# Multi-head causal attention: later keys of the diagonal blocks cleared by GpSimd in the probabilities, in place of a mask added on TensorE

**Profile.** The page is one execution under the profiler, slowest core; times in us unless marked ns, Lnnn a source line. Parts: engine busy times, 40 slices in busy tenths (PEclk is TensorE's granted clock), DMA queues, the critical chain, the costliest instruction groups (busy, mean ns, idle before and its releaser), DMA issues. The chain is left out here.

```text
span 2082.3 us, 31401 instructions
## 1 busy us (share of the span) xinstructions
PE 1713.3 (82%) x10283; PEld 1182.9 (57%) x10284; DVE 1174.4 (56%) x2152; ACT 894.8 (43%) x1656; POOL 558.9 (27%) x395
## 2 busy tenths in 40 slices
PE   5989999999769997399999656799998999832794
PEld 3347777777558995399999433233333333412573
DVE  5457787878544445411111134787887888768413
ACT  2477776776123333344444123066564656410011
POOL 0009998999401110033333003000000000000241
PEclk9789999999889999599999878599999999965697
DMA  2005565656240000466666433400202020020354
GB/s 74 3 10 120 117 125 107 122 111 128 56 199 0 0 0 12 152 203 205 195 197 194 139 90 114 158 2 3 56 3 56 3 56 2 2 81 0 113 165 126
DMA packets 89284, 182.01 MB, mean 87 GB/s; under 512 B 12530, under 2 KB 50252, under 8 KB 83516
## 3 DMA queue, kind: packets, MB, share of 16 engines
q1 hardware_dynamic: 63372, 136.69, 20.6%
q0 software_dynamic: 25792, 43.79, 11.8%
HBM read 120.06 MB, written 31.03 MB: 73 GB/s over the span
## 5 line engine op out<-in xcount | busy, mean ns | idle before, releaser
L1933 DVE TENSOR_REDUCE heads_partial<-heads_round 128x1 f32<-128x401 f32 (+11 forms) x715 | 370.1, 576 | 83.7 <-PE heads_round L1835 45.3
L590 POOL TENSOR_TENSOR mamba_read<-mamba_state,mamba_c_all 128x1024 f32<-128x1024 f32 x128 | 323.8, 2741 | 158.7 <-DVE mamba_state L570 155.9
L1917 ACT ACTIVATE heads_probs<-heads_scores 128x1024 f32<-128x1024 f32 (+4 forms) x296 | 260.3, 918 | 209.6 <-PE heads_scores L1864 107.6
L570 DVE TENSOR_TENSOR_SCAN mamba_state<-mamba_decay,mamba_a_log,mamba_ring 128x512 f32<-128x512 f32 x192 | 230.9, 1262 | 59.2 <-ACT mamba_decay L533 31.5
L1835 PE MATMUL heads_round<-heads_k,heads_q 96*128 96x401 bf16 (+11 forms) x715 | 226.8, 359 | 24.7 <-DVEq L1948 17.6
L533 ACT ACTIVATE mamba_decay<-mamba_dt,mamba_rate 128x512 f32<-128x512 f32 x256 | 184.3, 720 | 105.6 <-DVE mamba_state L570 101.4
L477 PEld LDWEIGHTS mamba_ring<-mamba_diag_b,mamba_x 128*128 128x128 f32 x1536 | 180.0, 192 | 26.3 <-issue 22.0
L477 PE MATMUL mamba_ring<-mamba_diag_b,mamba_x 128*128 128x128 f32 x1536 | 181.2, 275 | 2.2 <-issue 2.2
L1835 PEld LDWEIGHTS heads_round<-heads_k,heads_q 96*128 96x128 bf16 x715 | 63.3, 98 | 210.5 <-DVE heads_partial L1933 150.3
L1864 PE MATMUL heads_scores<-heads_q,heads_k 99*128 99x512 bf16 (+4 forms) x592 | 170.6, 359 | 5.3 <-issue 5.3
L489 PE MATMUL mamba_y_ps<-mamba_read,ident 128*128 128x512 f32 x288 | 139.4, 607 | 32.8 <-POOL mamba_read L590 32.8
(11 more groups left out here) (443 smaller groups left out, 2759.9 us busy)
## 6 DMA issues: line engine op xcount, KB each, us to landing
route_W<-in_L_ffn_W_dram SPq DMA_DIRECT2D x39, 1024.0 KB
mamba_inner<-mamba_read POOLq DMA_DIRECT2D x56, 512.0 KB
mamba_c_all<-mamba_spread SPq DMA_DIRECT2D x64, 256.0 KB, 3.3
heads_q<-heads_q SPq DMA_DIRECT2D x20, 384.0 KB, 5.7
heads_k<-heads_k SPq DMA_DIRECT2D x20, 300.2 KB, 8.2
route_b<-in_L_ffn_b_dram SPq DMA_DIRECT2D x39, 128.0 KB, 3.1
choice_W<-in_L_ffn_W1T_dram SPq DMA_DIRECT2D x8, 512.0 KB, 3.7
choice_W<-in_L_ffn_W3T_dram SPq DMA_DIRECT2D x8, 512.0 KB, 4.6
```

The source lines that it names most:

```text
L570: nc.vector.tensor_tensor_scan(state[p % STATES][:, u % PAIR, :], decay[u % DECAYS][:], ring[:, slot_of_unit[u] % RING, :], carry[:, n, m: ...
L590: nc.gpsimd.tensor_tensor(read[p % READS][:], state[p % STATES][:], c_all[k % 2][:].unsqueeze(1).broadcast_to([P, PAIR, C]), ALU.mult).the ...
L1917: nc.scalar.activation(probs[u % 2][0:m, 2 * p:2 * p + 2, c:512], scores[p][0:m, :, c:512], ACT.Exp, scale=SCALE).then_inc(probs_ready, 1)
L1933: V.reduce_max(partial[:, j * GT + t, c:c + 1], source[:, 0:size], AX_X).then_inc(piece_done, 1)
```

**Timings so far.**

| | before |
|---|---|
| time, median of 3 runs (lowest to highest) | 2072.43 us (2070.48 to 2073.59) |
| profiled execution, its own time | 2083.99 us |
| span of the profiled execution | 2082.3 us |
| TensorE matmul busy over the span | 1713.3 us (82%) |
| VectorE busy over the span | 1174.4 us (56%) |
| ScalarE busy over the span | 894.8 us (43%) |
| GpSimd busy over the span | 558.9 us (27%) |
| mask matmuls of the scores (L1867) | 208, median 219 ns, from 1350.8 to 1789.5 us |
| row maxima on VectorE (L1933) | 715, 370.1 us |
| longest single work of GpSimd: product of 1024 f32 per partition (L590, another stage) | 128, mean 2741 ns |

**Reference program.**

```python
def _L1_xattn_ref(q, k, v, w_q, w_k, w_v, w_o):      # q: (1, 2048, 256), k = v: (1, 1601, 256)
    N_HEADS = 16
    D_HEAD = D_MODEL // N_HEADS                      # 16
    qh = jnp.einsum('btd,ed->bte', q, w_q).reshape(B, T, N_HEADS, D_HEAD).transpose(0, 2, 1, 3)
    kh = jnp.einsum('btd,ed->bte', k, w_k).reshape(B, Tk, N_HEADS, D_HEAD).transpose(0, 2, 1, 3)
    vh = jnp.einsum('btd,ed->bte', v, w_v).reshape(B, Tk, N_HEADS, D_HEAD).transpose(0, 2, 1, 3)
    scores = jnp.einsum('bhqd,bhkd->bhqk', qh, kh) / np.sqrt(D_HEAD).astype(jnp.float32)
    mask = jnp.triu(jnp.ones((T, Tk), dtype=bool), k=1)
    scores = jnp.where(mask[None, None], -jnp.inf, scores)
    attn = jax.nn.softmax(scores, axis=-1)
    out = jnp.einsum('bhqk,bhkd->bhqd', attn, vh)
    return jnp.einsum('btd,ed->bte', out.transpose(0, 2, 1, 3).reshape(B, T, D_MODEL), w_o)
```

**Modification.** TensorE no longer adds the mask to the scores of the diagonal blocks, so the exponentials of later keys are computed as they are. Once both exponentials of a diagonal unit are there, GpSimd sets the later keys to zero in the block of 128 queries for all four heads, in place, and the mix of that unit waits for it. GpSimd's loop is written out, with the copy of the next quad's values ahead of each quad's clears. The mask `laterT` is no longer made; the mask of the max pieces stays.

```diff
--- before.py
+++ after.py
@@ -1560,7 +1560,6 @@
         attended = keep("attended", [P, TILES, D])
         ident_b = keep("ident_b", [P, P], BF16)
         later = keep("later", [P, P], BF16)
-        laterT = keep("laterT", [P, P], BF16)
         w_o_loaded = outer.enter_context(nc.semaphore("heads_w_o_loaded"))
         masks_made = outer.enter_context(nc.semaphore("heads_masks_made"))
 
@@ -1624,15 +1623,12 @@
                 def _(pool):
                     nc.gpsimd.memset(ident_b[:], 0.0).then_inc(zeroed, 1)
                     nc.gpsimd.memset(later[:], 0.0).then_inc(zeroed, 1)
-                    nc.gpsimd.memset(laterT[:], 0.0).then_inc(zeroed, 1)
-                    pool.wait_ge(zeroed, 3)
+                    pool.wait_ge(zeroed, 2)
                     nc.gpsimd.affine_select(out=ident_b[:], in_=ident_b[:], compare_op=ALU.not_equal, fill=1.0, base=0,
                                             pattern=[[-1, P]], channel_multiplier=1).then_inc(masks_made, 1)
                     nc.gpsimd.affine_select(out=later[:], in_=later[:], compare_op=ALU.is_ge, fill=BIG, base=0,
                                             pattern=[[-1, P]], channel_multiplier=1).then_inc(masks_made, 1)
-                    nc.gpsimd.affine_select(out=laterT[:], in_=laterT[:], compare_op=ALU.is_ge, fill=BIG, base=0,
-                                            pattern=[[1, P]], channel_multiplier=-1).then_inc(masks_made, 1)
-                    pool.wait_ge(masks_made, 3)
+                    pool.wait_ge(masks_made, 2)
                     for h in range(2):
                         for j in range(QUAD):
                             nc.gpsimd.memset(keys[h][j][ROWS:ALL, :], 1.0).then_inc(ones_made, 1)
@@ -1710,6 +1706,8 @@
 
             units = [(g, k) for g in range(GROUPS) for k in range(min(KT, (g + 1) * GT))]
             U = len(units)
+            diagonal = [u for u, (g, k) in enumerate(units) if k >= g * GT]
+            later_cleared = sem("later_cleared")
 
             def pieces_of(t):
 
@@ -1811,11 +1809,21 @@
 
                     pool.wait_ge(values_loaded, 32)
                     pool.sem_inc(values_free, 2)
-                    with pool.Fori(0, QUADS // 2) as i:
-                        for h in range(2):
-                            pool.wait_ge(values_free, i * 2 + (h + 1))
-                            copy_values(i * 2 + h, h)
+                    copy_values(0, 0)
+                    for quad in range(QUADS):
+                        if quad + 1 < QUADS:
+                            pool.wait_ge(values_free, quad + 2)
+                            copy_values(quad + 1, (quad + 1) % 2)
+                        for u in diagonal:
+                            g, k = units[u]
+                            c = (k - g * GT) * P
+                            m = ksize[k]
+                            pool.wait_ge(probs_ready, quad * (2 * U) + (2 * u + 2 + 2))
+                            block_of = probs[u % 2][0:m, :, c:c + P]
+                            nc.gpsimd.affine_select(out=block_of, in_=block_of, compare_op=ALU.is_ge, fill=0.0, base=0,
+                                                    pattern=[[0, QUAD], [1, P]], channel_multiplier=-1).then_inc(later_cleared, 1)
                     pool.wait_ge(values_ready, 2 * QUADS)
+                    pool.wait_ge(later_cleared, QUADS * len(diagonal))
 
                 @block.tensor
                 def _(pe):
@@ -1839,7 +1847,7 @@
                                                         start=False, stop=True)
                         last.then_inc(piece_ready, 1)
 
-                    pe.wait_ge(masks_made, 3)
+                    pe.wait_ge(masks_made, 2)
                     pe.wait_ge(ones_made, 2 * QUAD + 4)
                     pe.wait_ge(stack_loaded[0], LOADS * 16)
                     for n, (kind, g, at, c) in enumerate(first):
@@ -1853,7 +1861,6 @@
                                     u, p = step[1:]
                                     g, k = units[u]
                                     c = max(0, (k - g * GT) * P)
-                                    diag = k >= g * GT
                                     m = ksize[k]
                                     if k == 0 and p == 0:
                                         pe.wait_ge(minus_loaded[g], quad * (QUAD * 16) + QUAD * 16)
@@ -1862,10 +1869,7 @@
                                     for e in range(2):
                                         j = p * 2 + e
                                         last = nc.tensor.matmul(scores[p][0:m, e, c:512], keys[h][j][:, k * P:k * P + m],
-                                                                queries[h][j][:, g * GS + c:(g + 1) * GS], start=True, stop=not diag)
-                                        if diag:
-                                            last = nc.tensor.matmul(scores[p][0:m, e, c:c + P], ident_b[:, 0:m], laterT[:],
-                                                                    start=False, stop=True)
+                                                                queries[h][j][:, g * GS + c:(g + 1) * GS], start=True, stop=True)
                                     last.then_inc(scores_ready, 1)
                                 elif step[0] == "mix":
                                     u = step[1]
@@ -1876,6 +1880,8 @@
                                     if u == 0:
                                         pe.wait_ge(values_ready, quad * 2 + 2)
                                     pe.wait_ge(probs_ready, quad * (2 * U) + (2 * u + 2 + 2))
+                                    if u in diagonal:
+                                        pe.wait_ge(later_cleared, quad * len(diagonal) + (diagonal.index(u) + 1))
                                     if k == 0:
                                         pe.wait_ge(mixed_kept, quad * GROUPS + (g + 1))
                                     for j in range(QUAD):
```

**Estimate beforehand.** It took TensorE's order of work to set the attention loop's pace, VectorE's row maxima close behind. About 9 us back from the masks less 3 us for the clear gave 6 us gained: 2066.5 us, 2058 to 2074 in 8 of 10 cases.

**Effect.** About level: a run takes 0.26% less time than it did.

| | before | after |
|---|---|---|
| median of 20 runs each (lowest to highest) | 2073.67 us (2067.95 to 2078.67) | 2068.24 us (2062.79 to 2074.82) |
| ratio after to before, 95% interval | | 0.9974 (0.9964 to 0.9985) |
| profiled execution, its own time | 2083.99 us | 2071.80 us |
| attention loop, from the first scores to the last mix, in the traces | 441.6 us | 441.4 us |

The changed kernel is 0.26% faster, 5.4 us. The two profiled executions do not show this by themselves. The one of before took longer than any of its 20 timed runs, and 9.3 of the 12.3 us between the spans lie ahead of the attention loop, in stages of which the change touches only the making of the mask (the first scores start at 1350.33 and at 1341.07 us). Inside the loop the two traces differ by 0.2 us only. What the change did has to be read from unit to unit.

The account below looks back on a forecast made before the run.

Parts of the forecast that it names:

- The price of a mask matmul: On TensorE: 208 pipelined mask matmuls at 0.06 us from start to start, not their 0.22 us duration, cost 12.5 us.
- About 9 us come back: In the diagonal units: of the 12.5 us that the masks cost TensorE, about 9 us would be gained.
- The reason given: In narrow diagonal units VectorE's maxima bind, their number per unit staying while scores and mixes shrink; so not all 12.5 us return.
- The clear shows 3 us: GpSimd's clear: about 0.5 us exposed in a quad's last unit, less in its first; 3 us in four quads.
- The 0.2 us for two handoffs: Around GpSimd's clear, between exponentials and mix: 0.2 us for two handoffs, beside 0.8 us for the clear itself.
- In a quad's first unit, where some more was forecast: First unit of each quad: the clear would show there too, by less than the last unit's about 0.5 us.
- Hidden elsewhere, as forecast: Inner diagonal units: about 1.5 us free between exponentials and mix once the masks are gone, so the clear is hidden.
- The feared case: GpSimd's strided f32 clear takes 2.74 us, showing 1.4 us in each of 52 mixes: some 2133 us; slower at all 0.11.

**Why the prediction was right, and which terms of its sum were off.**

It forecast 2066.5 us, 6 us faster, as 9 us of TensorE's time given back and 3 us taken by the clear. The kernel became 5.4 us faster (2073.67 to 2068.24 us, ratio 0.9974, interval 0.9964 to 0.9985).

- **The main cause is the 208 mask matmuls taken off TensorE.** With them taken out and nothing put in their place (a kernel that lacks the mask in the diagonal blocks) the time was 5.2 us under that of before; with them put back beside the new clear it was as before (ratio 1.0002, 0.9987 to 1.0016); with three more behind each it was 30.0 us longer, 0.048 us a piece. The mask that is no longer made ahead of the loop is not the cause: with it made again the changed kernel kept its gain (ratio 0.9963).
- **The price of a mask matmul was read rightly from start to start** (0.06 us), not from its duration (0.22 us). The Trainium skill, "TensorE: Matmul & The Clock Gate", section "Wait — 56ns, not 53.3ns?", gives 55.6 ns from start to start for 128 columns at 2.4 GHz; the trace of before agrees with 0.06 us.
- **"About 9 us come back" was too much.** A quad is four heads; a mix is where TensorE mixes the values of one unit, a group of 512 queries against 128 keys. From mix to mix the second quad gained 1.87 us, 7.5 us if all four quads are taken so, out of 12.5. The reason given, that VectorE's row maxima bind in the narrow diagonal units, holds where it was looked at: a wide unit gave back all of its masks (2.89 to 2.65 us), the narrowest of the second group nothing (2.08 to 2.07 us), and there VectorE took 13 maxima in 6.50 us without a gap. What was mis-sized is how many units that touches: of the eight narrower units that have an interval of their own one gave back all, five 0.11 to 0.18 of 0.23 us, and two nothing.
- **"The clear shows 3 us" was too much as well.** A clear of 512 elements took 0.634 us, not 0.8. The 0.2 us for two handoffs stood on no row; measured, the clear starts 0.07 us after the exponentials and the mix 0.06 us after the clear. The clear was late only in the last unit of each quad, where the interval between mixes went from 1.65 to 2.03 us: 0.38 us, 1.5 us in four quads. In a quad's first unit, where some more was forecast, no mix waited for it. The two errors have opposite signs and cancelled, by luck: 7.5 - 1.5 = 6.0 us, less 0.3 us lost at the start of the fourth groups, an estimate of 5.7 us by the trace.
- **Hidden elsewhere, as forecast.** In the first diagonal unit of the second group the clear ended 0.82 us before its mix. With each clear made three times TensorE waited 21.4 us in 23 mixes and the kernel lost about 23 us, so there is slack, and it is short. The feared case, that the clear takes 2.74 us like GpSimd's product of 1024 elements, did not come: it took 0.634 us.
- **Not foreseen: the clock.** In the traced executions the loops are equally long (441.6 and 441.4 us), since the changed one spent more of it at 1.2 GHz: three stretches against one at the start of a fourth group, 1.66 us lost in the one of the second quad, and 9.2 us against 2.6 at the loop's start. In the timed runs the mean granted clock was 0.9065 in the changed kernel (20 runs) and in the one with the masks out and no clear (12 runs), 0.9074 with masks and clear (12 runs) and 0.9080 in the kernel before (29 runs), so some of what the masks gave was perhaps paid back there; how much is not shown. That the missing TensorE work causes these stretches is not shown either: with the masks out and no clear the one trace had a single stretch, and so had the one with the masks put back in the third group only, whose 12 runs had a mean clock of 0.9068.

**What to carry to other kernels.**

A matmul that is pipelined behind others costs the distance from its start to the next one, and taking it out gains that only in the stretches where its engine sets the pace; compare the interval between two fixed events unit by unit to see which those are. Work moved to an idle engine between two dependent steps is free only as far as the time between those steps reaches, and the end of a loop, where no other work stands between them, is where it shows first. Two profiled executions can hide a gain that 20 timed ones show: look at the granted clock in both before adding up their spans.

**What the runs showed of the hardware.**

GpSimd's select over 512 f32 per partition (128 partitions, in four cases 65) took 632 to 636 ns in all 52 executions, each while VectorE was taking maxima from PSUM; the one of 128 x 128 bf16 that made the mask took 282 ns, so here 384 more elements (of the wider type) cost 0.35 us. The Trainium skill, "GPSIMD Engine Reference", section "1. Specifications", says that GpSimd shares its SBUF interfaces with VectorE, with contention against VectorE's two-port modes or two SBUF inputs. No run here shows such contention: the maxima read one operand, from PSUM, and the 52 selects differ by 4 ns.
